# Second layer's cross attention: two alternating looped lanes against one unrolled pipeline

**Profile.** How to read it: one execution, slowest core, us unless ns; L and a number is a source line. 1 busy time by engine, 2 the same in 40 slices (tenths; PEclk the granted TensorE clock), 3 DMA queues, 4 the chain that set the end, 5 groups by cost and what they waited for, 6 DMA issues and landing times. The chain is left out here.

```text
span 2471.9 us, 41215 instructions
## 1 busy us (share of the span) xinstructions
PE 1973.6 (80%) x12802; PEld 1335.4 (54%) x12806; DVE 1639.7 (66%) x4351; ACT 1065.0 (43%) x2671; POOL 943.5 (38%) x1385
## 2 busy tenths in 40 slices
PE   5997579999487636999996567667799799999955
PEld 2554358888484314666664234444566456656544
DVE  5774757777598887666667878777676364645550
ACT  2664435555243322644654343323144354454521
POOL 3550246665402103444454431112365252523434
PEclk7998679999699857999998679888799899999978
DMA  1003411111400000000000000000000000000042
GB/s 38 1 2 126 173 27 21 20 20 15 153 1 0 0 0 1 1 0 0 0 1 1 0 1 0 1 0 0 2 2 2 5 1 0 0 0 0 0 124 79
DMA packets 34626, 50.63 MB, mean 20 GB/s; under 512 B 3289, under 2 KB 29017, under 8 KB 33856
## 3 DMA queue, kind: packets, MB, share of 16 engines
q1 hardware_dynamic: 26352, 40.73, 4.8%
q0 software_dynamic: 8144, 8.27, 2.1%
HBM read 39.00 MB, written 10.06 MB: 20 GB/s over the span
## 5 line engine op out<-in xcount | busy, mean ns | idle before, releaser
L2984 ACT ACTIVATE l3x_lane_p<-l3x_lane_s,l3x_lane_nmax 128x192 f32<-128x192 f32 (+1 forms) x256 | 119.1, 473 | 111.5 <-DVE l3x_lane_nmax L3042 111.5
L337 POOL TENSOR_TENSOR l2a_lane_p<-l2a_lane_p,l2a_lane_weight 128x512 f32<-128x512 f32 (+1 forms) x128 | 105.9, 828 | 110.8 <-DVE l2a_lane_weight L673 107.7
L2831 POOL TENSOR_TENSOR l3x_lane_pc<-l3x_lane_p,l3x_lane_rec 128x128 f32<-128x128 f32 x128 | 51.2, 400 | 245.0 <-DVE l3x_lane_rec L3049 243.8
L573 ACT ACTIVATE l2a_lane_p<-l2a_lane_r,l2a_lane_nmax 128x128 f32<-128x128 f32 (+1 forms) x256 | 106.0, 428 | 45.5 <-DVE l2a_lane_nmax L661 45.5
L435 PE MATMUL l2a_lane_r<-l2a_lane_kbd,l2a_lane_q 128*128 128x256 f32 (+1 forms) x256 | 109.4, 512 | 0.0
L2832 POOL TENSOR_TENSOR l3x_lane_p<-l3x_lane_p,l3x_lane_rec 128x512 f32<-128x512 f32 (+1 forms) x128 | 105.8, 827 | 0.0
L1153 DVE TENSOR_REDUCE l0a_nmax<-l0a_first 128x2 f32<-128x512 f32 x128 | 82.5, 687 | 34.6 <-PE l0a_first L943 32.5
L3042 DVE TENSOR_REDUCE l3x_lane_nmax<-l3x_lane_s 128x2 f32<-128x640 f32 (+1 forms) x128 | 87.9, 687 | 24.0 <-PE l3x_lane_s L2895 23.5
L2891 PE MATMUL l3x_lane_s<-l3x_lane_k,l3x_lane_q 64*128 64x320 f32 (+1 forms) x512 | 89.9, 428 | 10.4 <-ACT l3x_lane_p L2984 8.5
L943 PE MATMUL l0a_first<-l0a_km,l0a_q 32*128 32x512 f32 x256 | 90.6, 708 | 0.8 <-DVE l0a_nmax L1153 0.8
L393 PE MATMUL l2a_lane_r<-l2a_lane_xnT,L_attn_weights 128*128 128x256 f32 x384 | 90.5, 390 | 0.0
(11 more groups left out here) (821 smaller groups left out, 5949.3 us busy)
## 6 DMA issues: line engine op xcount, KB each, us to landing
L_ffn_weights<-L_ffn SPq DMA_DIRECT2D x1, 13435.0 KB, 35.8
l3f_w<-L_ffn_W SPq DMA_DIRECT2D x16, 256.0 KB, 5.8
L_attn_weights<-L_attn SPq DMA_DIRECT2D x1, 2449.0 KB, 10.9
L_xattn_weights<-L_xattn SPq DMA_DIRECT2D x1, 2114.0 KB, 19.8
L_ffn_weights<-L_ffn SPq DMA_DIRECT2D x16, 128.0 KB, 3.8
l0f_rows<-l0f_act SPq DMA_DIRECT2D x1, 1056.0 KB, 6.6
l0f_rowv<-L_ffn SPq DMA_DIRECT2D x1, 1024.0 KB, 4.8
l0f_acc<-sb_x SPq DMA_DIRECT2D x1, 1024.0 KB, 5.1
```

Of the source, the lines that this page charges most:

```text
L337: pool.tensor_tensor(P[:, :, 0:n], P[:, :, 0:n], by[:, i % self.PR, :].unsqueeze(2).to_broadcast([128, 2, n]), ALU.mult).then_inc(self.p_d ...
L573: e = act.activation(self.P[m][:, hh, 0:n], R.bank(k)[:, hh * S:hh * S + n], ACT.Exp, bias=self.nmax[:, m, hh:hh + 1], accum_out=self.sums ...
L2984: e = act.activation(self.P[m][:, hh, :, :].rearrange("p t k -> p (t k)")[:, 0:n], self.scores[:, hh * 512:hh * 512 + n], ACT.Exp, bias=se ...
```

**Starting point.**

| what | value |
|---|---|
| time, median of 3 runs (range) | 2474.67 us (2470.62 to 2484.12) |
| the profiled execution's own time | 2474.03 us |
| its span in the trace | 2471.9 us |
| busy share of the span: PE, DVE, ACT, POOL | 80%, 66%, 43%, 38% |
| this stage: first score product starts | 750.4 us |
| this stage: last addition into x ends (855.21 + 0.43) | 855.64 us |
| granted TensorE clock, 745 to 860 us, mean | 0.92 |
| busy from 745 to 860 us (115 us): PE, DVE, ACT, POOL | 90.10, 94.21, 45.53, 19.71 us |
| one exponential of a quarter (line 1565), mean | 629 ns |
| one copy of transposed probabilities (line 1559), mean | 594 ns |
| one query bias and copy (line 1541), mean | 474 ns |

**Task.**

```python
x = x + _L1_xattn_ref(_layernorm(x, axis=-1), ctx_1024, mask_BxS2_bk0, ...)

def _L1_xattn_ref(tgt, src, src_padded_mask, q_w, q_b, kv_w, kv_b, proj_w, proj_b):
    ...
    kv = (src @ kv_w.T + kv_b).reshape(Bb, Ns, 2, HEADS, HEAD_DIM)
    kv = jnp.transpose(kv, (2, 0, 3, 1, 4))
    k, v = (kv[0], kv[1])
    q = (tgt @ q_w.T + q_b).reshape(Bb, Nt, HEADS, HEAD_DIM).transpose(0, 2, 1, 3)
    attn = jnp.einsum('bhqd,bhkd->bhqk', q, k) * SCALE
    attn = jnp.where(src_padded_mask[:, None, None, :], -jnp.inf, attn)
    attn = jax.nn.softmax(attn, axis=-1)
    out = jnp.einsum('bhqk,bhkd->bhqd', attn, v)
    out = out.transpose(0, 2, 1, 3).reshape(Bb, Nt, C)
    out = out @ proj_w.T + proj_b
    return out
```

**Modification.** The old function is renamed and stays for the third layer. A new function of the old name serves this stage. It is unrolled, has one lane, and goes through 32 quarters and seven further steps; buffers alternate between batches, and scores rotate through three PSUM banks. TensorE transposes the differences from the maxima before the exponential, which ScalarE takes straight from PSUM into the transposed probabilities. The probabilities are then the stationary operand (128 keys of two heads by 128 rows), and 18 columns move: 16 value features of two heads and two columns of ones. The results have rows on partitions; VectorE inverts 32 denominators a partition, multiplies, and TensorE turns the 128 by 128 blocks back before the projection. The output bias is added to x by GpSimd, which also fills the keys of the next batch.

```diff
--- before.py
+++ after.py
...
-def cross_attention(nc, g, name, wts, mode):
+def looped_attention(nc, g, name, wts, mode):
...
-        cross_attention(nc, g, "l2xs", wts, "stats")
+        looped_attention(nc, g, "l2xs", wts, "stats")
         temperature(nc, g, wts)
-        cross_attention(nc, g, "l2x", wts, "tempered")
+        looped_attention(nc, g, "l2x", wts, "tempered")
+
+
+def cross_attention(nc, g, name, wts, mode):
+
+
+
+    assert mode == "plain"
+    HI, NI, SR = 8, 4, 3
+    N, C, d = B * NI, H // 2, D // H
+    SCALE = d ** -0.5
+    st = Stage(nc, name)
+    w, loaded, x, ident = wts.of, wts.loaded, g["x"], g["ident"]
+    scores = [st.ps(f"s{i}") for i in range(SR)]
+    across = [st.ps(f"t{i}") for i in range(2)]
+    mixed, product, last = st.ps("mixed"), st.ps("product"), st.ps("last")
+    nrm = [Norm(Lane(st, n, 2), x) for n in range(2)]
+    kT, qbias = st.sb("kT", [128, B, SC]), st.sb("qbias", [128, 1])
+    ctx2 = [st.sb(f"ctx2{i}", [128, 2, SC]) for i in range(2)]
+    vbd = [st.sb(f"vbd{i}", [128, C, 2 * d + 2]) for i in range(2)]
+    xnT = [st.sb(f"xnT{i}", [128, S]) for i in range(2)]
+    q_sb = [st.sb(f"q{i}", [128, S]) for i in range(2)]
+    kbd = [st.sb(f"kbd{i}", [128, H, SC]) for i in range(2)]
+    less = [st.sb(f"less{i}", [128, HI, SC]) for i in range(3)]
+    top = [st.sb(f"top{i}", [128, HI]) for i in range(4)]
+    PT = [st.sb(f"pt{i}", [128, C, S]) for i in range(2)]
+    O, OT, rec = st.sb("o", [128, QT, C, 2, d]), st.sb("ot", [128, S]), st.sb("rec", [128, QT, C, 2])
...
+        @block.gpsimd
...
+            for s in STEPS:
+                b, i = divmod(s, NI)
+                if b < B and i == 0:
+                    nrm[b % 2].wait(pool, b // 2)
+                    pool.tensor_tensor(x[:, QT * b:QT * b + QT, :], x[:, QT * b:QT * b + QT, :],
+                                       w("ob").unsqueeze(1).to_broadcast([128, QT, D]), ALU.add).then_inc(biased, 1)
+                if b + 1 < B and i in (1, 2):
+                    if b >= 1:
+                        pool.wait_ge(scored, NI * b)
+                    lone_keys(pool, b + 1, i - 1).then_inc(kbd_done, 1)
+                if b + 1 < B and i == 3:
+                    both_halves(b + 1)
+                if b + 2 < B and i == 3:
+                    nrm[b % 2].pool(pool, (b + 2) // 2)
...
+        @block.tensor
+        def _(pe):
+            def turn_rows(b):
+                nrm[b % 2].wait(pe, b // 2)
+                if b:
+                    pe.wait_ge(v_done, 2 * b)
+                for t in range(QT):
+                    mm = pe.transpose(mixed[:, t * 128:t * 128 + 128], nrm[b % 2].xn[:, t, :], ident[:, :])
+                mm.then_inc(xt_filled, 1)
+
+            def queries(b):
+                pe.wait_ge(xt_done, b + 1)
+                pe.matmul(mixed[:, 0:S], w("q"), xnT[b % 2][:, :], start=True, stop=True).then_inc(q_filled, 1)
+
+            pe.wait_ge(loaded, 16)
+            pe.matmul(scores[0][:, :], w("k"), g["ctxT"][:, :, :], start=True, stop=True).then_inc(kT_filled, 1)
+            turn_rows(0)
+            queries(0)
+            pe.wait_ge(kT_done, 1)
+            for s in STEPS:
+                b, i = divmod(s, NI)
+                if s < N:
+                    t, hh = divmod(i, 2)
+                    if i == 0:
+                        pe.wait_ge(q_done, b + 1)
+                        pe.wait_ge(kbd_first, 1)
+                        pe.wait_ge(kbd_done, 2 * b + 1)
+                    if s >= SR:
+                        pe.wait_ge(lessened, s - SR + 1)
+                    bank = scores[s % SR]
+                    pe.matmul(bank[:, :], q_sb[b % 2][:, t * 128:t * 128 + 128],
+                              kbd[b % 2][:, hh * HI:hh * HI + HI, :], start=True, stop=False)
+                    pe.matmul(bank[:, :].rearrange("p (h k) -> p h k", h=HI), g["onesb"][:, :],
+                              g["pad"][:, b, :].unsqueeze(1).to_broadcast([128, HI, SC]),
+                              start=False, stop=True).then_inc(scored, 1)
+                j = s - 2
+                if 0 <= j < N:
+                    pe.wait_ge(lessened, j + 1)
+                    if j >= 2:
+                        pe.wait_ge(exped, j - 1)
+                    for m in range(4):
+                        mm = pe.transpose(across[j % 2][:, m * 128:m * 128 + 128], less[j % 3][:, 2 * m:2 * m + 2, :],
+                                          ident[:, :])
+                    mm.then_inc(turned, 1)
+                if i == 0 and b >= 2:
+                    pe.wait_ge(o_done, b - 1)
+                    pe.wait_ge(q_done, min(b, B - 1) + 1)
+                    for t in range(QT):
+                        mm = pe.transpose(mixed[:, t * 128:t * 128 + 128], O[:, t, :, :, :], ident[:, :])
+                    mm.then_inc(back, 1)
+                if i == 1 and b >= 2:
+                    pe.wait_ge(ot_done, b - 1)
+                    if b >= 3:
+                        pe.wait_ge(added, b - 2)
+                    for t in range(QT):
+                        mm = pe.matmul(last[:, t * 128:t * 128 + 128], OT[:, t * 128:t * 128 + 128], w("o"),
+                                       start=True, stop=True)
+                    mm.then_inc(o_filled, 1)
+                if i == 1 and b < B:
+                    pe.wait_ge(ctx2_done, b + 1)
+                    pe.wait_ge(q_done, b + 1)
+                    if b >= 2:
+                        pe.wait_ge(ot_done, b - 1)
+                    pe.matmul(mixed[:, 0:D], ctx2[b % 2][:, :, :], w("v"), start=True, stop=True).then_inc(v_filled, 1)
+                if i == 2 and b + 1 < B:
+                    turn_rows(b + 1)
+                if i == 3 and b + 1 < B:
+                    queries(b + 1)
+                if i == 2 and 1 <= b <= B:
+                    p = b - 1
+                    pe.wait_ge(exped, NI * b)
+                    pe.wait_ge(v_done, 2 * b)
+                    if p >= 1:
+                        pe.wait_ge(o_done, p)
+                    for t in range(QT):
+                        for c in range(C):
+                            at = (t * C + 2 * (c % 4) + c // 4) * (2 * d + 2)
+                            mm = pe.matmul(product[:, at:at + 2 * d + 2], PT[p % 2][:, c, t * 128:t * 128 + 128],
+                                           vbd[p % 2][:, c, :], start=True, stop=True)
+                    mm.then_inc(weighed, 1)
+
+        @block.scalar
+        def _(act):
+            def rows_across(b):
+                act.wait_ge(xt_filled, b + 1)
+                act.activation(xnT[b % 2][:, :], mixed[:, 0:S], ACT.Copy).then_inc(xt_done, 1)
+
+            def queries(b):
+                act.wait_ge(q_filled, b + 1)
+                if b >= 2:
+                    act.wait_ge(scored, NI * (b - 1))
+                act.activation(q_sb[b % 2][:, :], mixed[:, 0:S], ACT.Identity, scale=SCALE, bias=qbias[:, :])\
+                    .then_inc(q_done, 1)
+
...
+            for s in STEPS:
+                b, i = divmod(s, NI)
+                j = s - 2
+                if 0 <= j < N:
+                    bj, ij = divmod(j, NI)
+                    t, hh = divmod(ij, 2)
+                    act.wait_ge(turned, j + 1)
+                    if bj >= 2:
+                        act.wait_ge(weighed, bj - 1)
+                    act.activation(PT[bj % 2][:, 4 * hh:4 * hh + 4, t * 128:t * 128 + 128],
+                                   across[j % 2][:, :].rearrange("p (m q) -> p m q", m=4), ACT.Exp).then_inc(exped, 1)
+                if i == 0 and b >= 2:
+                    act.wait_ge(back, b - 1)
+                    if b >= 3:
+                        act.wait_ge(o_filled, b - 2)
+                    act.activation(OT[:, :], mixed[:, 0:S], ACT.Copy).then_inc(ot_done, 1)
+                if i == 2 and b + 1 < B:
+                    rows_across(b + 1)
+                if i == 3 and b + 1 < B:
+                    queries(b + 1)
+
+        @block.vector
+        def _(v):
+            for n in range(2):
+                nrm[n].take_moments(v, 0)
+            nrm[0].norm_rows(v, 0)
+            v.wait_ge(loaded, 16)
+            v.wait_ge(kT_done, 1)
+            lone_keys(v, 0, 0).then_inc(kbd_first, 1)
+            for s in STEPS:
+                b, i = divmod(s, NI)
+                if s < N:
+                    v.wait_ge(scored, s + 1)
+                    v.tensor_reduce(top[s % 4][:, :], scores[s % SR][:, :].rearrange("p (h k) -> p h k", h=HI),
+                                    AX.X, ALU.max).then_inc(topped, 1)
+                j = s - 1
+                if 0 <= j < N:
+                    v.wait_ge(topped, j + 1)
+                    if j >= 3:
+                        v.wait_ge(turned, j - 2)
+                    v.tensor_tensor(less[j % 3][:, :, :], scores[j % SR][:, :].rearrange("p (h k) -> p h k", h=HI),
+                                    top[j % 4][:, :].unsqueeze(2).to_broadcast([128, HI, SC]), ALU.subtract)\
```

(97 more changed lines are left out.)

**Predicted.** TensorE was taken to bound the stage: eight batches save 12.5 us, the ends cost 4, so 8 are gained at best and small waits take half. Predicted 2470 us, range 2460 to 2482.

**Outcome.** New time over old: 1.0043, so close to no change.

The kernel got slower: 2487.09 us (median of 17 runs, 2478.62 to 2496.37) against 2475.96 us (17 runs, 2467.17 to 2484.12). The ratio is 1.0043, with a 95% interval of 1.0029 to 1.0056. The forecast was 2470 us in a range of 2460 to 2482, with a chance of 0.62 on a change within 0.5% and 0.26 on a faster kernel. The measured time lies above the range; the kernel is slower by 0.43%.

The account below looks back on a forecast made before the run.

Parts of the forecast that it names:

- What bounds the stage: Second layer's cross attention: TensorE needs 11.2 us a batch; VectorE falls to some 8.5 and no longer binds.
- The price of the value products: On TensorE, 32 stationary loads a batch, following each other at 0.11 us, were to cost 3.5 us.
- The wait for the queries: Once a batch TensorE waits while ScalarE does an exponential, then the queries; about 1.1 us idle.
- The time of a batch: TensorE's 11.2 us of work plus the queries' wait: 12.3 to 12.4 us a batch against 13.96.
- The ends of the stage: Pipeline drain after the last scores, about 11 us, less 5 and 2 given back at first and last batches: 4 us.
- The count of the old products: In the kernel before, 32 small products a batch at each of two lines, where both batches' ends coincide.
- The way to a slower kernel: Single chain's hand-overs also stop TensorE at transposes and value bias, 2 us a batch more: about 2487 us; slower 0.12.

**Why the prediction was wrong.**

The main cause of the slower kernel is TensorE's granted clock. The change replaced value products with 256 moving columns by a burst of 32 loads and 32 matmuls of only 18 columns a batch, and in or behind each such burst the clock fell from 2.4 to 1.2 GHz, although the profile shows no gap in TensorE's work. With the burst in its place and with as many loads, but 128 columns moving in each product (and the sixteen products in another order), the clock stayed at full speed in these batches and the kernel took 2473.36 us instead of 2487.09; with the 18-column products spread over the four quarters of a batch it took 2474.51 us. Before the change it took 2475.96 us. The clock is thus worth some 13 us, more than the whole slowdown of 11. That the order alone kept the clock up was not tested; against it speaks that the 18-column products also left it up, in their old order, once score products stood between them.

Point by point:

- **What bounds the stage** was right. TensorE sets the pace; it was busy in 84.07 of 87.56 us of six batches of the changed stage by the profile, and VectorE in 45.86, 7.6 us a batch where 8.5 was forecast.
- **The price of the value products**, 3.5 us a batch from loads that follow each other at 0.11 us, was right at full clock, where a burst took 3.5 to 3.57 us. Where the clock fell within it, it took up to 4.45.
- **The wait for the queries** was set at 1.1 us a batch and measured 0.6. The profile shows no other wait of TensorE in these batches.
- **The time of a batch** was set at 12.3 to 12.4 us by adding such durations. This is the step that failed. TensorE's came from stretches at full clock, and the sum took it, without a reason, that the new products would leave the clock there. With the clock at 1.00 and 128 columns moving a batch does take 12.0 us; the changed kernel took 14.6 at a mean clock of 0.81. The share missing from full speed is 0.19 x 87.56 = 16.6 us in six batches, and the excess over 12.0 is 87.56 - 72.08 = 15.5 us (in an execution 6.5 us above the median): the clock accounts for the difference.
- **The ends of the stage** were set at 4 us: a drain of 11 us, less 7 that the first two batches and the last give back. The drain was close: 852.19 - 840.08 = 12.1 us from the start of the last score product with 128 columns moving, 13.9 in the changed kernel. The term as a whole was mis-sized, also without the fall behind the bursts. With 128 columns moving a batch took 13.58 - 12.01 = 1.57 us less than before, 12.6 over eight. The forecast had 12.5, by luck: it put both the batch before (13.96, the longest of three rounds) and the new one (12.3 to 12.4) too long. Yet from the first score product to the last addition that kernel took 852.19 - 748.93 = 103.3 us, 1.9 less than the 105.2 before, so the ends cost 10.7 us and not 4. Of these, 3.5 come from the accounting: eight batches at 13.58 us are 108.7, so the stage before was already shorter than eight of its own batches, and the forecast took the full saving of eight off it. Another part is the start, where the first two score products ran at half clock (2.04 and 1.92 us) and those of the kernel before at full clock (1.02). Some 2 us were thus gained in this stretch with 128 columns moving, instead of the 8 that the forecast called the most.
- **The count of the old products**, 32 a batch at each of two lines, was misread: the trace has 128 of each of two groups in eight batches, 16 a batch, all of one line. No term rests on it.
- **The way to a slower kernel** that was named, hand-overs of the single chain that stop TensorE 2 us more a batch, had the right time (2487 us) by luck, for the wrong reason. The profile shows no wait at the transposes or the value bias in the six batches, only the 0.6 us a batch for the queries, and with the value products of before the single chain took 10.9 us a batch where the two alternating lanes took 13.6.

With the value products of before and the rest of the change the kernel took 2468.3 us, 0.37% less than before. Compared with it the turned products cost twice. At full clock a batch takes 12.0 instead of 10.9 us: 3.5 us of loads replace 1.9 us of products and the results have to be turned back, while TensorE's wait for VectorE that goes away with them is only 0.36 us a batch. And the fall of the clock adds another 2.6 us.

The Trainium skill, page "TensorE: Matmul & The Clock Gate", section "Why this matters for your kernels", advises to keep TensorE busy and lists idle gaps between bursts as what returns it to half rate. This case's trace shows that avoiding gaps was not enough here: TensorE's longest wait in the changed batches was 0.6 us, by the profile it was busier than before the change (96% of the stretch against 45.70 of 55.84 us, 82%), and its mean clock was lower, 0.81 against 0.94.

What is left open: why the half clock lasts for three or four groups of instructions after some bursts (batches of 13.5 to 13.7 us) and through the whole next quarter as well after another (16.67 us). No run isolated this.

**What to carry to other kernels.**

A burst of matmuls whose time is all weight loads is priced not only by its loads: read the granted clock in the stretch behind it, and compare the same product's duration on both sides of it (here 1.02 and 2.05 us). Where such a burst can't be avoided, mix its products with wide ones, or let each move more columns under the load that it waits for anyway; both kept the clock at full speed here, and a batch took 11.9 and 12.0 us instead of 14.6. And when a change joins two ideas, time each alone: here the straight pipeline with the old products was a gain of 0.37% that the turned products hid. Last, when a saving per batch is added up, check that the batches fill the stretch it is taken off: here eight times 13.96 us are 111.7, and that stretch had 105.2.

**What was unexpected of the hardware.**

A TensorE that the profile shows busy without a gap ran at half clock: in the stretch 817.40 to 819.00 us it was busy for all of its 1.60 us at a granted clock of 0.50, right behind 3.8 us in which it was busy without a break too, with 18-column products and their loads. (The ends of matmuls in the profile are modelled, so busy does not mean that columns moved all the time.) Moving 128 columns instead of 18 behind each load cost nothing: 3.57 against 3.50 to 3.57 us for 32 of them.
